# A transformer block on one core: when GpSimd fills the value tiles, and the order of TensorE's first transposes

### What does this kernel compute?

```python
qkv = x @ w_attn + b_attn                    # b_attn is not zero
q, k, v = heads(split(qkv))                  # 16 heads of 8 channels
att = softmax(where(causal, q @ k.T / sqrt(8), -inf))
x = layernorm(x + (att @ v) @ w_proj + b_proj)
x_prev = x shifted by one position
r = sigmoid((mu_r*x + (1-mu_r)*x_prev) @ W_r.T)
k = (mu_k*x + (1-mu_k)*x_prev) @ W_k.T
x = layernorm(x + r * (relu(k)**2 @ W_v.T))
```

### What does the change do?

GpSimd waits for low[1], that is for VectorE's last low part, before it fills vals[0], clears k_st[1] and fills vals[1]. TensorE turns x first and the bias row second. VectorE copies the second half of xT first and b_cols second.

```diff
@@ TensorE
             pe.wait_ge(ident_ready, 2)
+            pe.wait_ge(xin_loaded[0], 16)
+            for half in range(2):
+                for t in half_tiles(half):
+                    last = pe.transpose((sh_ps, ex_ps[0])[half][:, t * P:(t + 1) * P], x_in[0][:, t, :], ident[:, :])
+                last.then_inc(x_turned[half], 1)
             pe.wait_ge(b_rows_ready, 10)
             for i in range(4):
                 last = pe.transpose(pv_ps[:, i:i + 1], b_turn[:, i, :], ident[0:1, 0:1])
             last.then_inc(b_turned, 1)
-            pe.wait_ge(xin_loaded[0], 16)
-            for half in range(2):
-                for t in half_tiles(half):
-                    last = pe.transpose((sh_ps, ex_ps[0])[half][:, t * P:(t + 1) * P], x_in[0][:, t, :], ident[:, :])
-                last.then_inc(x_turned[half], 1)
@@ VectorE
                 first_order(w_first[i][:, :], w_in[:, i * C:(i + 1) * C], w_first_ready)
+            dve.wait_ge(x_turned[1], 1)
+            dve.tensor_copy(xT[:, HALF:T], ex_ps[0][:, HALF:T]).then_inc(xT_first, 1)
             dve.wait_ge(b_turned, 1)
             dve.tensor_copy(b_cols[:, :], pv_ps[:, 0:4]).then_inc(b_cols_ready, 1)
-            dve.wait_ge(x_turned[1], 1)
-            dve.tensor_copy(xT[:, HALF:T], ex_ps[0][:, HALF:T]).then_inc(xT_first, 1)
@@ GpSimd
                                fill=MASKED, base=0, pattern=[[-1, P]], channel_multiplier=1).then_inc(mask_ready, 1)
+            pool.wait_ge(low[1], 1)
             values_prepared(0)
```

More of the change, by code:

```diff
@@ L551, in _ @@
             pe.wait_ge(ident_ready, 2)
[L552 to L555, removed]
             pe.wait_ge(xin_loaded[0], 16)
@@ L560, in _ @@
                 last.then_inc(x_turned[half], 1)
+            pe.wait_ge(b_rows_ready, 10)
+            for i in range(4):
+                last = pe.transpose(pv_ps[:, i:i + 1], b_turn[:, i, :], ident[0:1, 0:1])
+            last.then_inc(b_turned, 1)
             pe.wait_ge(xT_first, 2)
```

### What did one profiled run look like?

One profiled execution on the slowest core, in us unless ns is written; L12 is line 12 of the kernel. 1 busy time (PEld: TensorE's weight loads), 2 busy tenths in 40 slices (PEclk: granted clock), 3 DMA queues, 4 the chain that ended last, 5 costly groups with the idle time before them and its releaser, 6 DMA issues.

```text
span 328.0 us, 7818 instructions
## 1 busy us (share of the span) xinstructions
PE 284.1 (87%) x2450; PEld 117.7 (36%) x2450; DVE 286.8 (87%) x1292; ACT 251.8 (77%) x504; POOL 211.8 (65%) x356
## 2 busy tenths in 40 slices
PE   3848887999899979997999889988999798969872
PEld 1502332334344424442353335342534243312441
DVE  7579888999999999999999999999899899961375
ACT  1202797779897989798979898998889896689440
POOL 8300284648587857887688758874987488455832
PEclk9975799999999999999999999999999999997997
DMA  2072051214110521144113411243104310011011
GB/s 84 8 168 70 7 142 52 64 47 121 53 47 8 151 81 35 34 119 116 34 36 99 134 33 35 58 125 87 33 24 129 83 36 1 3 35 33 2 32 32
DMA packets 32939, 20.43 MB, mean 62 GB/s; under 512 B 7297, under 2 KB 32898, under 8 KB 32898
## 3 DMA queue, kind: packets, MB, share of 16 engines
q1 hardware_dynamic: 31394, 19.08, 21.8%
q10 hardware_dynamic: 1504, 0.85, 1.1%
HBM read 4.72 MB, written 2.10 MB: 21 GB/s over the span
## 4 chain that ended last, share of the span: by engine, by line
DVE 40%; POOL 27%; issue 16%; PE 6%; ACT 5%; SPq 3%; DMA 2%; POOLq 0%; DVEq 0%; ACTq 0%
DVE masked L851 25%; POOL probs L1104 10%; POOL mixT L1169 5%; POOL x_res L1145 2%; POOL rstd L1155 2%; POOL kact L1173 2%; DVE stats L885 2%; ACT probs L675 2%; ACT x L719 2%; DVE mv L892 2%; DVE y_rows L869 2%; DVE h L898 1%; DVE ynT L880 1%; SPq L317 1%; DVE m_max L851 1%
## 5 line engine op out<-in xcount | busy, mean ns | idle before, releaser
L851 DVE CUSTOM_DVE_ANT_0 masked<-mx_ps,mask_wide 128x384 f32<-128x384 f32 (+3 forms) x512 | 217.5, 481 | 8.3 <-PE mx_ps L485 7.8
L675 ACT ACTIVATE probs<-ex_ps 128x512 f32<-128x512 f32 x320 | 172.9, 607 | 29.7 <-PE ex_ps L500 29.3
L485 PE MATMUL mx_ps<-k_st,q_st 64*128 64x384 bf16 (+3 forms) x512 | 108.7, 312 | 13.9 <-DMA k_st<-k_part 6.9
L500 PE MATMUL ex_ps<-q_st,k_st 64*128 64x128 bf16 (+3 forms) x512 | 103.0, 304 | 10.7 <-DMA q_st<-m_turn 6.1
L1104 POOL TENSOR_SCALAR_AFFINE_SELECT probs<-probs 128x512 f32<-128x512 f32 x128 | 80.1, 639 | 34.7 <-ACT probs L675 34.1
L516 PE MATMUL pv_ps<-probs,vals 128*32 128x512 f32 (+3 forms) x1024 | 95.6, 447 | 3.1 <-DVE y_rows L869 2.1
L500 PEld LDWEIGHTS ex_ps<-q_st,k_st 64*128 64x128 bf16 x512 | 33.0, 94 | 96.1 <-ACT probs L675 66.0
L485 PEld LDWEIGHTS mx_ps<-k_st,q_st 64*128 64x128 bf16 x512 | 34.1, 95 | 34.3 <-DVE m_max L851 16.9
L851 DVE DVE_READ_ACCUMULATOR2_ANT m_max<- 128x1 f32 x512 | 42.3, 83 | 0.0
L516 PEld LDWEIGHTS pv_ps<-probs,vals 128*32 128x32 f32 x1024 | 20.6, 108 | 32.9 <-issue 23.9
L1112 POOL CAST m_part<-m_max 128x16 bf16<-128x16 f32 x32 | 6.3, 198 | 30.6 <-DVE m_max L851 30.6
(11 more groups left out here) (143 smaller groups left out, 347.2 us busy)
## 6 DMA issues: line engine op xcount, KB each, us to landing
q_st<-q_part SPq DMA_DIRECT2D x42, 128.0 KB
k_st<-k_part SPq DMA_DIRECT2D x42, 128.0 KB, 2.4
x_in<-in_L_attn_x_dram SPq DMA_DIRECT2D x8, 256.0 KB, 2.9
q_st<-m_turn SPq DMA_DIRECT2D x128, 2.0 KB
x_res<-in_L_attn_x_dram SPq DMA_DIRECT2D x8, 256.0 KB, 2.8
out_dram<-o_sb SPq DMA_DIRECT2D x7, 256.0 KB, 2.6
q_st<-q_part SPq DMA_DIRECT2D x4, 96.0 KB
k_st<-k_part SPq DMA_DIRECT2D x4, 96.0 KB, 3.1
```

The source lines that it names most:

```text
L485: last = mm(ps[:, at:at + n], q_st[b % 2][side, slot, t * P:(t + 1) * P], k_st[b % 2][side, slot, 0:n], start=True, stop=True)
L500: last = mm(ps[:, at:at + n], k_st[b % 2][side, slot, t * P:(t + 1) * P], q_st[b % 2][side, slot, t * P:T], start=True, stop=True)
L675: act.activation(dst, src, ACT.Exp, scale=SCALE).then_inc(exp_done, 1)
L851: last = dve.tensor_tensor_reduce(out=masked[unit % len(masked)][:, at:at + n], in0=mx_ps[unit % MX_BANKS][:, at:at + n], in1=mask_wide[:, ...
```

### What were the times without the change?

| | us |
|---|---|
| median of 3 runs | 330.85 |
| all three | 329.65 to 331.15 |
| the profiled execution, its own time | 329.82 |
| its span, first to last instruction | 328.0 |
| VectorE busy in it | 286.8 |
| TensorE busy in it | 284.1 |
| ScalarE busy in it | 251.8 |
| GpSimd busy in it | 211.8 |

### Faster or slower?

Change in run time: -1.3%.

The changed kernel takes 326.66 us, the median of four runs (325.33 to 327.36), against 330.89 for the kernel before: the ratio is 0.9867, with a 95% interval of 0.9833 to 0.9900. That is 4.2 us less, and by the interval 3.3 to 5.5; 4.5 and 325.9 were forecast. Every ratio in this document leaves out runs more than 1.5% above the fastest of their kernel in the group. The profiled execution took 327.36, with a span of 325.6, which is 2.4 less than the span before. So the size is right, but in the two profiles it is the sum of a larger gain and a loss.

What follows compares the result with a forecast made beforehand. The prediction took the loop's start to be set by VectorE's small copies, held by GpSimd's fills. The start 4.5 us earlier, order included and moved fills at nothing, off 330.4 gave 325.9 us; range 324.2 to 328.6.

Steps and rivals of the forecast that it cites:

- The copies wait for running fills: In the preparation, VectorE's small copies wait until GpSimd's running fill ends; three pieces take 1.78 to 1.94 us.
- 4.5 us at the first product: Eleven copies at 0.11 us end at 6.37, so TensorE's first product starts at 6.72 instead of 11.19.
- The moved fills cost nothing: Fills moved behind VectorE's last low part end near 19.4, smallest slack 3.6 us, and slow no VectorE work: cost 0.
- rival C: VectorE's first maxima wait behind the moved fills: 2.3 us lost, 328.2 us; chance 0.07.
- The order worth 1.0 us: TensorE's x transposes before the bias transposes, hidden by VectorE's copies: 1.0 us, already included in the 4.5.
- B: Rival: TensorE's clock falls before the first products, each 2.1 us longer, nearly all gain gone, 330.1 us; chance 0.04.
- The clock as a rival that costs little: Low clock before the first products (330.1 us, chance 0.04) or lasting into the loop (332 or more, chance 0.03).
- The sum: Whole kernel: 4.5 us off the average 330.4 of four times shown, giving 325.9 us; chance 0.81.

Runs made afterwards that it cites:

- the 18 idle matmuls: The kernel before with 18 more idle matmuls in TensorE's pause from 4.4 to 9.0 us, nothing else; ratio 0.9990 to the kernel before.
- the second group: Runs on one chip of one fill more, 18 idle matmuls, the changed kernel again (327.01 us) and it with both idle-matmul additions, beside the kernel before (331.89 us).
- the changed kernel with idle matmuls: The changed kernel plus 26 idle matmuls of TensorE in the pause before the first maxima; 325.52 us, ratio 0.9786 to the kernel before.

### Why was the prediction right, point by point?

- **The copies wait for running fills.** Right, and shown from three sides: the fills put back bring the waits back at the same places, an added fill moves their ends with its own, and fills of a quarter make waits of about a quarter. The Trainium skill (SBUF — State Buffer, Who interferes with whom) says that a copy in a two-port mode and a GpSimd instruction exclude each other for the whole instruction; the ends 0.03 to 0.05 us apart agree. No run shows in which mode these copies ran.
- **4.5 us at the first product.** Right: 4.52. Eleven copies at 0.11 gave 6.37, and they ended at 6.28.
- **The moved fills cost nothing.** Right. The clearing took 1.76 and the maxima beside a fill 0.69; rival C is out. The Trainium skill's rule that the prediction set beside this term, no contention for one SBUF input, agrees.
- **The order worth 1.0 us.** Too small. Between the profiles with and without it, 1.3 us lie at the product's start and 0.95 in its speed. The step that failed is the reading in B that TensorE kept its full clock through the pause from 4.41 to 9.04. It had not reached it: the trace of the kernel before has no clock record ahead of a rise at 16.70, the view gives 1.00 where there is none, and the seven idle matmuls ahead of the pause start 0.43 us apart, as slow as at half clock. So the 2.09 us that the prediction took for a product at full clock are those of half, 1.14 those of full, and B's product of 4 us has no ground. Of the 0.95 the clock's earlier rise is the cause (shown by the 18 idle matmuls, 7.04 against 16.70); that the order alone brings it is not shown.
- **The clock as a rival that costs little.** Half right. No case of the rivals came. In the two profiles the low clock reached 8.2 us into the loop instead of 4.4, with 0.9 lost there, and the late falls lie where about 2 more are lost; but the 4.4 is the exception among the profiles without the change, and such falls come without it too. With the low stretch held off in both kernels the profiled executions differ by 4.9.
- **The sum.** 4.5 was forecast and 4.2 measured, with 3.3 to 5.5 by the interval, and 4.9 between the medians of the second group (331.89 and 327.01); so 0.3 needs no cause. That the sum came so close is in part luck: the 0.95 that was overlooked and the 0.9 lost in the loop nearly cancel in the profiles, and late falls fall on both kernels, on some runs more than on others. How much they take on average was not settled.

### What carries over to other kernels?

Look for VectorE copies whose ends lie a few hundredths of a us behind the end of a GpSimd instruction: such copies may be waiting. Here moving the GpSimd work took the wait away, and cutting it into quarters cut the wait to 0.50 us. Count how many copies pass with each fill before you price it, since what matters is the number of fills met and not how many there are. Read TensorE's speed from the durations of a matmul of known size as well as from the granted clock, ahead of the first recorded change above all. Order its work so that what is ready first comes first.

### What did the runs show of the hardware that was not expected?

The views of the profile give a granted clock of 1.00 at the first product in the kernel before, in the kernel with the wait alone and in the changed one, but the same product takes 2.09, 2.09 and 1.14; 18 idle matmuls ahead of it alone bring it from 2.09 to 1.14. The 1.00 is no reading: each trace's first clock record is the rise to full, at 16.70, 12.70 and 4.93 in these three, and the views show 1.00 where there is no record, and count it so in the mean clocks. The idle matmuls tell the level there. These are the seven at the start of the kernel before and, at full clock, the 26 of the changed kernel with idle matmuls (one is missing from the records):

```profile
1.24 3.17 PE L526 MATMUL ex_ps<-idle 128*128 128x512 bf16 x7 [1.24 <-DVE idle L945]
```

```profile
9.44 5.77 PE L526 MATMUL ex_ps<-idle 128*128 128x512 bf16 x25
```

By their starts they are 0.43 and 0.22 us apart, so TensorE begins at the lower level, 1.2 GHz. The Trainium skill (TensorE: Matmul & The Clock Gate, Part 1) warns that clock events in a trace have been seen to be unreliable; here the recorded events agree with the durations (with the wait alone, matmuls of one size start 0.21 us apart up to 12.6 and 0.11 apart from 12.8), and only the time ahead of the first one misleads.

In the five profiles with both the wait and the new orders the rise came between 4.46 and 5.63, ahead of the product. With the orders alone TensorE worked without a gap from 1.24 to 5.49, then paused to 9.04, and the rise came at 16.50; with the shorter fills it came at 3.95, and the clock was down again from 7.36 to 10.77. What sets the moment was not found.

Once low, the clock stayed at half from 11.8 to 35.6 us, with TensorE busy 17.8 of the 23.4 us of the row above, and in other profiles to 31.8, 37.2 and 41.2. In the steady loop, at 36 to 260, TensorE was busy 0.93 of the time and the clock held; yet single falls came later at places that differ between two profiles of one kernel.
